# Cross-attention and feed-forward block on 8 cores: a new order of the work on every engine, with VectorE's two low parts of tile 0 side by side

## Chip, cores and metric

One Trainium2 chip, all 8 cores. Each core computes one of the 8 batch elements; the cores exchange nothing. The metric is the device time of the slowest core in microseconds (us).

## What is computed

Per core: 56 query rows of width 128, and a context of 1500 rows of width 128. The query is normalised, attends with 16 heads of width 64 to the context plus one "null" key, and the result goes through Wo and a second norm. Then a feed-forward part follows whose weights are rounded to -1, 0, 1 and whose activations are rounded to 8 bits.

```
q = stable_layernorm(layernorm(x), g_in) @ Wq;  k, v = split(context @ Wkv)
k, v = [null_k, k], [null_v, v]
attn = softmax(q * SCALE @ k.T)
x = x + stable_layernorm((attn @ v) @ Wo, g_out)
x = x + bitlinear(silu(bitlinear(y, w_gate)) * bitlinear(y, w_up), w_down),  y = layernorm(x)
```

## The kernel before

**Tiles and stages.** The kernel never forms k or v. It multiplies each head's query with Wk (`queries`, `key_queries`; four pieces of heads, `qk_hi` and `qk_lo`) and scores the 16 x 56 = 896 (head, row) pairs directly against the context. The 896 rows are 7 tiles of 128. A tile t goes through these steps:

- TensorE, `score_tile(t)`: 3 banks of up to 512 keys; each bank is three matmuls of float32 high and low parts. The banks of even and odd tiles alternate in `scores`, so tile t waits for the exponentials of tile t-2.
- VectorE, `maxima(t)`: the row maximum (L645) and `neg_max` (L656, L660). Tiles 0 and 1 are done bank by bank.
- ScalarE, `exp(t, n)` (L479), then the float16 high parts of banks 0 and 1, `first_high_parts(t)` (L490). VectorE makes the high part of bank 2, `last_high_part(t)` (L676).
- Low parts (exact value minus high part): VectorE for bank 1 (and bank 0 of tile 0), L685; GpSimd for banks 0 and 2, L404.
- SyncE: three DMA transposes per tile (L345), one for each bank, into `pT`. They are called T1 to T18 below, three for each of tiles 0 to 5; each waits for its high and its low part. Tile 6 is "turned" on TensorE instead (`turn`, L940), and ScalarE and VectorE take its high and low parts from there (`turned_high`, `turned_low`).
- TensorE, `context_sum(t)`: 36 matmuls of 128x128 (L1007 to L1009), 12 for each bank, into bank `attn`; every one waits for its transpose. `spread_sums(t)` (L960) spreads the inverse row sums, and VectorE drains the sum with `drain_attn(t)` (L710).
- `values_of` (L1030) and `project` (L1043) turn finished heads into the output; four groups.

**The context's parts.** `square_total` (TensorE, L977) adds ScalarE's sums of squares; VectorE's `context_square` (L633) and GpSimd's `context_root` (L385) make a scale, GpSimd's `high_context(n)` (L391, three) and VectorE's `low_context(n)` (L639, three) the float16 parts that `context_sum` multiplies with.

**Order.** Nothing is scheduled by a tool: each engine runs a list written by hand, in that order, and waits on semaphores. Behind the last `project`, VectorE runs a serial tail of norm, quantisation and feed-forward (from L802), in which the other engines do short pieces. TensorE is kept busy there with dummy matmuls (L885).

Of the kernel before, what the change touches and what calls it, by code (L numbers as in the profile page):

```python
# [5 lines left out]
ALU = mybir.AluOpType  # L6
# [51 lines left out]
GROUPS = ((0, 2), (2, 4), (4, 6), (6, 7))  # L58
READY = [0] + [t1 * P // (2 * N) * 2 for _, t1 in GROUPS]
# [17 lines left out]
def build(nc, a, out):  # L77

    with ExitStack() as stack:
# [71 lines left out]
        inv_rows = sb("inv_rows", [P, TILES, P])  # L151
# [77 lines left out]
        inv_rows_ready = sem("inv_rows_ready")  # L229
# [89 lines left out]
        attn_bank = [attn[:]] * (TILES - 1) + [scores[:, 3]]  # L319
# [7 lines left out]

        pairs_ready = [h // 2 for h in READY]

# [45 lines left out]
        def _(pool):  # L375
# [37 lines left out]
            def round_weights(k):  # L413
                pool.wait_ge(weights_scale, 1)
                pool.tensor_scalar(ffn[:, k, :], ffn[:, k, :], wscale[:, k:k + 1], ROUND, ALU.mult, ALU.add
                                   ).then_inc(weights_step, 1)
                pool.wait_ge(weights_step, k + 1)
                pool.tensor_scalar(ffn[:, k, :], ffn[:, k, :], -ROUND, 1.0, ALU.add, ALU.mult
                                   ).then_inc(weights_rounded, 1)
# [25 lines left out]
        def _(act):  # L445
# [47 lines left out]

            def turned_high(t, b):
# [4 lines left out]
            def repeat_inverses(t):  # L499
                act.wait_ge(inv_ready, t + 1)  # L500
                nc.scalar.activation(inv_rows[:, t, :], ones[:], ACT.Copy, scale=inv_sum[:, t:t + 1]
                                     ).then_inc(inv_rows_ready, 1)

            def copy_spread(t):
                act.wait_ge(inv_spread, t + 1)
                if t >= 2:
                    act.wait_ge(attn_drained, t - 1)
                nc.scalar.copy(spread[:, t % 2, :], side[:, 0:P]).then_inc(spread_copied, 1)

            def copy_null_output():  # L510
                act.wait_ge(null_out_filled, 1)
                nc.scalar.copy(null_out[:], side[0:H, P:P + D]).then_inc(null_out_ready, 1)
# [6 lines left out]
            def copy_values(g):  # L519
                pairs = slice(pairs_ready[g], pairs_ready[g + 1])  # L520
                act.wait_ge(values_filled, g + 1)
                nc.scalar.copy(values[:, pairs, :], values_bank[g][:, pairs, :]).then_inc(values_ready, 1)

# [16 lines left out]
            exp(1, 0)  # L540
            first_high_parts(1)
            high_queries(3)
            repeat_inverses(0)
            for t in range(2, TILES - 1):
                exp(t, 0)
                first_high_parts(t)
                repeat_inverses(t - 1)
                copy_spread(t - 2)
                if t == 2:
                    copy_null_output()  # L550
# [4 lines left out]
            repeat_inverses(5)  # L555
# [4 lines left out]
            repeat_inverses(TILES - 1)  # L560
            copy_spread(5)
            copy_nulls()
            copy_values(1)
            copy_spread(6)
            copy_values(2)
            copy_values(3)

# [13 lines left out]
        def _(dve):  # L581
# [66 lines left out]
            def low_maximum(t):  # L648
                dve.wait_ge(maxima_found, maxes(t) - 1)
                dve.tensor_tensor(low_neg[:, t:t + 1], part_neg[:, t, 0:1], part_neg[:, t, 1:2], ALU.min  # L650
# [18 lines left out]

            def last_high_part(t):  # L670
                i = t % HALVES
                dve.wait_ge(pads_cleared, 1)
                dve.wait_ge(exp_done, exps(t, BANKS - 1))
                if t >= HALVES:
                    dve.wait_ge(pT_landed[i][BANKS - 1], 16 * landings(t - HALVES))
                dve.tensor_copy(halves[:, i, BANKS - 1, 0, :], probs[:, t % PROBS, (BANKS - 1) * BANK:]  # L676
                                ).then_inc(hi_ready, 1)
# [27 lines left out]
            def drain_attn(t):  # L705
                if t == 0:
                    dve.wait_ge(inv_ctx_ready, 1)
                dve.wait_ge(spread_copied, t + 1)
                dve.wait_ge(attn_ready, t + 1)
                dve.scalar_tensor_tensor(attnT[:, rows_of(t)], attn_bank[t][:, 0:P], inv_ctx[:],  # L710
# [460 lines left out]
```

## Time and profile before

| | |
|---|---|
| median of 3 runs | 74.01 us (73.64 to 74.3) |
| the profiled execution | 73.77 us |
| its span (first to last instruction, slowest core, core 2) | 72.2 us |
| spans of the 8 cores | 70.8 to 72.2 us |
| granted TensorE clock, core 2 | 0.998 of full speed |
| TensorE matmul busy | 59.9 us, 83% |
| VectorE busy | 47.9 us, 66% |
| ScalarE busy | 33.5 us, 46% |
| GpSimd busy | 27.3 us, 38% |
| chain that ended last, by engine | TensorE 33%, DMA 18%, VectorE 12%, SyncE's queue 10%, ScalarE 9% |

A busy share is an average over stages. All times below are from the start of the span of core 2, unless a group says otherwise. In a timeline row the columns are start, duration (from the first start to the last end where a row has several, "x2"), engine, line, operation, output<-inputs, and in brackets the idle time of the engine before it with what ended it. 1.5 us of the execution's time lie around the span.

### The profile page before, as it was taken

The numbers are of one execution on the slowest core, as the hardware profiler recorded it, in microseconds if no ns is written. First come the engines' busy times: TensorE is split into PE (matmuls) and PEld (weight loads), VectorE is DVE, ScalarE is ACT, GpSimd is POOL, SyncE is SP. The second block draws the span as 40 slices with busy tenths as digits, with TensorE's granted clock in tenths as the row PEclk, the third lists the DMA queues.
The fourth block names the chain that finished last, engine by engine and source line by source line (L and its number), as shares of the span: only waits on it lengthen the run. The fifth ranks groups of instructions, "written<-read, shape, count | busy, mean of one in ns | idle before, by whom it ended". The sixth has DMA issues, their size and how long they took to land.

```text
span 72.2 us, 1866 instructions; the slowest of 8 cores (70.8 to 72.2 us)
## 1 busy us (share of the span) xinstructions
PE 59.9 (83%) x554; PEld 49.3 (68%) x554; DVE 47.9 (66%) x122; ACT 33.5 (46%) x70; POOL 27.3 (38%) x40
## 2 busy tenths in 40 slices
PE   1999879999399879985998699689899999919650
PEld 1774657788387778866967589469789968707430
DVE  0341394588879999999899657866701268866840
ACT  2500361644999696048982881598131073004010
POOL 3430000006804997927677544251198202130000
PEclk9999999999999999999999999999999999999999
DMA  0689999989205972999909999909960000000000
GB/s 0 142 166 265 336 267 290 361 285 323 105 0 115 173 147 47 174 187 178 79 10 281 199 178 194 170 2 194 184 129 16 7 0 0 0 0 0 0 9 16
DMA packets 20570, 9.44 MB, mean 131 GB/s; under 512 B 19233, under 2 KB 19408, under 8 KB 20560
## 3 DMA queue, kind: packets, MB, share of 16 engines
q1 hardware_dynamic: 20560, 9.32, 65.4%
q8 instruction: 5, 0.08, 0.7%
q14 instruction: 5, 0.04, 0.2%
HBM read 4.56 MB, written 0.03 MB: 64 GB/s over the span
## 4 chain that ended last, share of the span: by engine, by line
PE 33%; DMA 18%; DVE 12%; SPq 10%; ACT 9%; issue 8%; POOL 5%; DVEq 1%; ACTq 0%; POOLq 0%
DMA ctxT<-in_ctxT 9%; SPq L345 9%; DMA pT<-halves 8%; ACT probs L479 5%; PE scores L925 4%; PE scores L1043 3%; PE scores L926 3%; PE scores L927 3%; PE attn L1007 3%; ACT halves L490 3%; DVE part_neg L645 2%; POOL halves L404 2%; PE attn L1009 2%; PE attn L1008 2%; PE scores L940 2%
## 5 line engine op out<-in xcount | busy, mean ns | idle before, releaser
L404 POOL TENSOR_TENSOR halves<-probs,halves 128x512 f16<-128x512 f32 x11 | 14.7, 1334 | 11.0 <-DVE halves L676 8.9
L1007 PE MATMUL attn<-pT,ctx_parts 128*128 128x128 f16 x72 | 12.6, 219 | 2.8 <-DMA pT<-halves 1.1
L479 ACT ACTIVATE probs<-scores,neg_max 128x1501 f32<-128x1501 f32 (+2 forms) x11 | 11.6, 1057 | 5.6 <-DVE neg_max L656 4.1
L885 PE MATMUL attn<-ones 128*128 128x256 bf16 x80 | 12.1, 318 | 1.5 <-DVE ones L727 1.5
L645 DVE TENSOR_REDUCE part_neg<-scores 128x1 f32<-128x1501 f32 (+2 forms) x11 | 12.4, 1145 | 1.3 <-PE scores L930 1.3
L1009 PE MATMUL attn<-pT,ctx_parts 128*128 128x128 f16 x72 | 12.6, 219 | 0.0
L1008 PE MATMUL attn<-pT,ctx_parts 128*128 128x128 f16 x72 | 12.6, 219 | 0.0
L885 PEld LDWEIGHTS attn<-ones 128*128 128x128 bf16 x80 | 8.7, 113 | 3.9 <-issue 1.9
L1007 PEld LDWEIGHTS attn<-pT,ctx_parts 128*128 128x128 f16 x72 | 7.0, 98 | 3.9 <-issue 3.9
L925 PE MATMUL scores<-ctxT_hi,qk_hi 128*128 128x512 f32 (+1 forms) x21 | 9.0, 428 | 0.7 <-DVE qk_lo L624 0.5
L926 PE MATMUL scores<-ctxT_lo,qk_hi 128*128 128x512 f32 (+1 forms) x21 | 8.2, 389 | 0.0
L927 PE MATMUL scores<-ctxT_hi,qk_lo 128*128 128x512 f32 (+1 forms) x21 | 8.1, 388 | 0.0
L1008 PEld LDWEIGHTS attn<-pT,ctx_parts 128*128 128x128 f16 x72 | 7.0, 98 | 0.0
L1009 PEld LDWEIGHTS attn<-pT,ctx_parts 128*128 128x128 f16 x72 | 7.0, 98 | 0.0
L490 ACT CAST halves<-probs 128x1024 f16<-128x1024 f32 x6 | 6.3, 1046 | 0.8 <-ACT probs L479 0.6
L925 PEld LDWEIGHTS scores<-ctxT_hi,qk_hi 128*128 128x128 f32 x21 | 4.0, 189 | 1.8 <-issue 1.1
L385 POOL TENSOR_TENSOR ctx_scale<-ctx_square,minus_half 128x1 f32<-128x1 f32 x1 | 0.6, 565 | 11.8 <-DVE ctx_square L633 11.8
L685 DVE TENSOR_TENSOR halves<-probs,halves 128x512 f16<-128x512 f32 x7 | 4.8, 683 | 0.4 <-ACT halves L490 0.4
L381 POOL TENSOR_TENSOR rstd<-var_eps,minus_half 56x1 f32<-56x1 f32 x3 | 1.7, 553 | 8.0 <-DVE var_eps L813 4.5
L710 DVE SCALAR_TENSOR_TENSOR attnT<-attn,inv_ctx,spread 128x128 f32<-128x128 f32 x6 | 2.0, 340 | 3.8 <-PE attn L1009 3.8
L927 PEld LDWEIGHTS scores<-ctxT_hi,qk_lo 128*128 128x128 f32 x21 | 3.9, 188 | 0.8
L926 PEld LDWEIGHTS scores<-ctxT_lo,qk_hi 128*128 128x128 f32 x21 | 4.0, 189 | 0.5
(155 smaller groups left out, 111.9 us busy)
## 6 DMA issues: line engine op xcount, KB each, us to landing
ctx<-in_ctx SPq DMA_DIRECT2D x1, 768.0 KB, 10.6
ffn<-in_ffn SPq DMA_DIRECT2D x1, 768.0 KB, 14.0
wo_nulls<-in_wo SPq DMA_DIRECT2D x1, 528.0 KB, 12.6
ctxT<-in_ctxT SPq DMA_DIRECT2D x1, 512.0 KB, 6.7
wqk<-in_wqk SPq DMA_DIRECT2D x1, 512.0 KB, 7.9
wv<-in_wv SPq DMA_DIRECT2D x1, 512.0 KB, 11.2
head<-in_wqk SPq DMA_DIRECT2D x1, 288.0 KB, 3.8
pT<-halves SPq DMA_TRANSPOSE x18, 3.5
```

Of the source, the lines that this page charges most:

```text
L345: sp.dma_start_transpose(pT[:, b, :, :, rows_of(t)].rearrange("p h c n -> p (h c) n"), halves[:, i, b, :, :].rearrange("p h n -> p (h n)") ...
L404: pool.tensor_tensor(halves[:, i, b, 1, :], probs[:, t % PROBS, b * BANK:(b + 1) * BANK], halves[:, i, b, 0, :], ALU.subtract).then_inc(lo ...
L479: nc.scalar.activation(probs[:, t % PROBS, b0 * BANK:c1], score_span(t, (b0, b1)), ACT.Exp, bias=neg_max[:, t:t + 1], accum_out=part_sum[: ...
L490: nc.scalar.copy(halves[:, i, 0:BANKS - 1, 0, :], probs[:, t % PROBS, 0:(BANKS - 1) * BANK].rearrange("p (b n) -> p b n", n=BANK)).then_in ...
L645: dve.tensor_reduce(part_neg[:, t, n:n + 1], score_span(t, (b0, b1)), AX.X, ALU.max, negate=True).then_inc(maxima_found, 1)
L885: nc.tensor.matmul(bank[:, 0:2 * P], warm[:, 0:P], warm, start=True, stop=True)
L925: nc.tensor.matmul(dst, qk_hi[:, rows], ctxT_hi[:, keys], start=True, stop=False)
L926: nc.tensor.matmul(dst, qk_hi[:, rows], ctxT_lo[:, keys], start=False, stop=False)
L927: last = nc.tensor.matmul(dst, qk_lo[:, rows], ctxT_hi[:, keys], start=False, stop=True)
L1007: nc.tensor.matmul(dst, ctx_parts[:, 0, c, :], pT[:, b, 0, i, rows], start=(c == 0), stop=False)
L1008: nc.tensor.matmul(dst, ctx_parts[:, 0, c, :], pT[:, b, 1, i, rows], start=False, stop=False)
L1009: last = nc.tensor.matmul(dst, ctx_parts[:, 1, c, :], pT[:, b, 0, i, rows], start=False, stop=(c == CHUNKS - 1))
```

## The change

The computation and nearly all instructions stay; their order and their engines change.

- **TensorE**: `square_total` stands one score bank earlier; bank 0 of tile 2 stands between `queries(2)` and `key_queries(2)`; `null_output` moves from behind `score_tile(4)` to ahead of `score_tile(3)` and into bank `attn`; the sum of tile 6 goes ahead of that of tile 5 (`SUMS`, `PLACE`), and the groups of heads follow; two thirds of sum 4 stand between the turns of tile 6; sum 3 goes to another bank. `spread_sums` reads `inv_sum` broadcast instead of ScalarE's 128 columns of copies.
- **VectorE**: `last_high_part` leaves it; `low_context(0)` stands ahead of tile 0's low parts, which now stand side by side, and `low_context(1)` ahead of `maxima(2)`; `drain_attn(0)` stands ahead of low part (2,1); the weights' last step leaves it; `context_square` stands ahead of the third maximum of tile 0.
- **ScalarE**: gets `last_high_part` for tiles 0 to 5 and `whole_weights` (three casts), loses `repeat_inverses` (seven).
- **GpSimd**: its three `high_context` stand together, ahead of every low part.

```diff
-GROUPS = ((0, 2), (2, 4), (4, 6), (6, 7))
+SUMS = tuple(range(TILES - 2)) + (TILES - 1, TILES - 2)
+PLACE = tuple(SUMS.index(t) for t in range(TILES))
+GROUPS = (((0, 1), 2), ((2, 3), 4), ((4, 7), 6), ((5, 6), 7))
...
-        attn_bank = [attn[:]] * (TILES - 1) + [scores[:, 3]]
+        attn_bank = [attn[:]] * 3 + [scores[:, 3], attn[:]] * 2
...
-            high_context(0)
-            high_context(1)
+            for n in range(BANKS):
+                high_context(n)
             for t in range(TILES):
                 for b in POOL_BANKS[t]:
                     low_part(t, b)
-                if t == 0:
-                    high_context(2)
...
+            def last_high_part(t):
+                i = t % HALVES
+                act.wait_ge(pads_cleared, 1)
+                act.wait_ge(exp_done, exps(t, BANKS - 1))
+                if t >= HALVES:
+                    act.wait_ge(pT_landed[i][BANKS - 1], 16 * landings(t - HALVES))
+                nc.scalar.copy(halves[:, i, BANKS - 1, 0, :], probs[:, t % PROBS, (BANKS - 1) * BANK:]
+                               ).then_inc(hi_ready, 1)
...
             exp(1, 0)
+            last_high_part(0)
             first_high_parts(1)
             high_queries(3)
-            repeat_inverses(0)
+            copy_null_output()
+            last_high_part(1)
             for t in range(2, TILES - 1):
                 exp(t, 0)
                 first_high_parts(t)
-                repeat_inverses(t - 1)
+                last_high_part(t)
                 copy_spread(t - 2)
...
+            low_context(0)
             low_part(0, 0)
+            low_part(0, 1)
             high_queries(2)
             low_queries(2)
-            low_part(0, 1)
-            last_high_part(0)
+            low_context(1)
             sum_rows(0)
             invert_sums(0)
             maxima(2)
-            low_context(0)
-            low_context(1)
             low_queries(3)
-            last_high_part(1)
             low_part(1, 1)
             invert_sums(1)
             low_context(2)
             invert_scale()
             maxima(3)
             for t in range(2, TILES - 1):
-                last_high_part(t)
+                if t == 2:
+                    drain_attn(0)
                 low_part(t, 1)
...
-            score_tile(1, (0, 1))
+            score_tile(1, (0,))
             square_total()
-            score_tile(1, (2,))
+            score_tile(1, (1, 2))
             queries(2)
+            score_tile(2, (0,))
             key_queries(2)
             key_queries(3)
-            score_tile(2)
+            score_tile(2, (1, 2))
+            null_output()
             score_tile(3)
             context_sum(0, (0, 1))
             spread_sums(0)
             score_tile(4)
-            null_output()
             context_sum(0, (2,))
```

VectorE, from neg_max of tile 1 (L660) to the reciprocals of tile 0, before (`halves` are the parts of the exponentials, L685 low and L676 high):

```order
L660 TENSOR_SCALAR neg_max<-part_neg,low_neg 128x1 [waits maxima_found,low_neg_ready]
L685 TENSOR_TENSOR halves<-probs,halves 128x512 [waits first_hi_ready]
L619 CAST qk_hi<-attn 128x112 [waits qk_filled]
L624 TENSOR_TENSOR qk_lo<-attn,qk_hi 128x112 [waits qk_hi_ready_2]
L685 TENSOR_TENSOR halves<-probs,halves 128x512 [waits first_hi_ready]
L676 CAST halves<-probs 128x512 [waits pads_cleared,exp_done]
L695 TENSOR_REDUCE row_sum<-part_sum 128x1 [waits exp_done]
L703 RECIPROCAL inv_sum<-row_sum 128x1 [waits sum_found]
L645 TENSOR_REDUCE part_neg<-scores 128x1 [waits scores_ready]
```

And the same place of VectorE in the changed kernel (L669 is neg_max, L648 a context low part, L654 the maximum):

```order
L669 TENSOR_SCALAR neg_max<-part_neg,low_neg 128x1 [waits maxima_found,low_neg_ready]
L648 SCALAR_TENSOR_TENSOR ctx_parts<-ctx,ctx_scale,ctx_parts 128x512 [waits ctx_hi_ready]
L685 TENSOR_TENSOR halves<-probs,halves 128x512 [waits first_hi_ready] x2
L628 CAST qk_hi<-attn 128x112 [waits qk_filled]
L633 TENSOR_TENSOR qk_lo<-attn,qk_hi 128x112 [waits qk_hi_ready_2]
L648 SCALAR_TENSOR_TENSOR ctx_parts<-ctx,ctx_scale,ctx_parts 128x512 [waits ctx_hi_ready]
L695 TENSOR_REDUCE row_sum<-part_sum 128x1 [waits exp_done]
L703 RECIPROCAL inv_sum<-row_sum 128x1 [waits sum_found]
L654 TENSOR_REDUCE part_neg<-scores 128x1 [waits scores_ready]
```

Two context low parts have moved ahead of the maximum of tile 2, and the cast has gone.

TensorE around the turns of tile 6 in the changed kernel (L942 a turn; L1012 the first matmul of a third of sum 4, whose transposes are `pT_landed_1_0` and `_1_1`):

```order
L1012 MATMUL attn<-pT,ctx_parts 128x128 [waits attn_drained,pT_landed_1_0]
...
L942 MATMUL scores<-identity,probs 128x128 [waits pads_cleared,exp_done]
L942 MATMUL scores<-identity,probs 128x128 x3
L1012 MATMUL attn<-pT,ctx_parts 128x128 [waits attn_drained,pT_landed_1_1]
...
L942 MATMUL scores<-identity,probs 128x128 [waits pads_cleared,exp_done]
L942 MATMUL scores<-identity,probs 128x128 x3
```

Before, the three turns (L940) stood together, with nothing between them that waits for a DMA, and sum 4 began behind them:

```order
L940 MATMUL scores<-identity,probs 128x128 [waits pads_cleared,exp_done]
L940 MATMUL scores<-identity,probs 128x128 x3
L940 MATMUL scores<-identity,probs 128x128 [waits pads_cleared,exp_done]
L940 MATMUL scores<-identity,probs 128x128 x3
L960 MATMUL side<-identity,inv_rows 128x128 [waits spread_copied,inv_rows_ready]
L1007 MATMUL attn<-pT,ctx_parts 128x128 [waits attn_drained,pT_landed_1_0]
```

A turn now has a third of sum 4, and with it a transpose's landing, ahead of it.

## Rows read from the trace of the kernel before

**Rows 1.** The page, busy share of the 16 DMA engines in 40 slices.

```profile
DMA  0689999989205972999909999909960000000000
```

**Rows 2.** Chain of waits in order of time: start us, us, what.

```profile
15.89 0.34 PE attn L977 x4
...
27.28 1.24 SPq L345
...
31.66 1.26 SPq L345
...
34.51 5.94 DMA pT<-halves
...
43.73 1.73 DVE part_neg L645
...
48.35 0.63 PE scores L940 x4
```

**Rows 3.** Timeline of VectorE (DVE).

```profile
15.51 0.66 DVE L645 TENSOR_REDUCE part_neg<-scores 128x1 f32<-128x477 f32 x1
16.34 0.21 DVE L660 TENSOR_SCALAR neg_max<-part_neg,low_neg 128x1 f32<-128x1 f32 x1 [0.18 <-DVE part_neg L645]
...
22.84 1.72 DVE L645 TENSOR_REDUCE part_neg<-scores 128x1 f32<-128x1501 f32 x1
...
24.77 1.41 DVE L639 SCALAR_TENSOR_TENSOR ctx_parts<-ctx,ctx_scale,ctx_parts 128x512 f16<-128x512 f32 x2
...
26.52 0.97 DVE L676 CAST halves<-probs 128x512 f16<-128x512 f32 x1
...
28.09 1.58 DVE L639 SCALAR_TENSOR_TENSOR ctx_parts<-ctx,ctx_scale,ctx_parts 128x512 f16<-128x512 f32 x1
...
29.66 1.70 DVE L645 TENSOR_REDUCE part_neg<-scores 128x1 f32<-128x1501 f32 x1
...
31.63 0.43 DVE L676 CAST halves<-probs 128x512 f16<-128x512 f32 x1
```

**Rows 4.** Timeline of TensorE (PE), matmuls.

```profile
29.49 1.92 PE L968 MATMUL side<-wo_nulls 128*16 128x128 f32 x16
...
33.23 0.22 PE L1007 MATMUL attn<-pT,ctx_parts 128*128 128x128 f16 x1 [0.93 <-DVE attnT L710]
...
40.58 0.22 PE L1007 MATMUL attn<-pT,ctx_parts 128*128 128x128 f16 x1 [0.66 <-DMA pT<-halves]
...
46.89 0.63 PE L940 MATMUL scores<-identity,probs 128*128 128x128 f32 x4 [0.71 <-ACT probs L479]
...
55.07 0.22 PE L1007 MATMUL scores<-pT,ctx_parts 128*128 128x128 f16 x1
...
57.17 0.45 PE L1030 MATMUL scores<-attnT,wv 128*64 128x56 f32 x8
```

**Rows 5.** Timeline of GpSimd (POOL).

```profile
17.47 2.04 POOL L391 TENSOR_TENSOR ctx_parts<-ctx,ctx_scale 128x512 f16<-128x512 f32 x2
...
25.53 1.68 POOL L404 TENSOR_TENSOR halves<-probs,halves 128x512 f16<-128x512 f32 x1
...
29.67 1.15 POOL L404 TENSOR_TENSOR halves<-probs,halves 128x512 f16<-128x512 f32 x1
```

**Rows 6.** Timeline of ScalarE (ACT).

```profile
15.07 0.19 ACT L454 ACTIVATION_READ_ACCUMULATOR squares<-ctxT 128x1 f32 x1
...
33.67 1.05 ACT L490 CAST halves<-probs 128x1024 f16<-128x1024 f32 x1 [0.20 <-ACT probs L479]
```

**Rows 7.** DMA queues from 34.8 to 37.8: packets, MB, share of 16 engines.

```profile
q8 instruction: 1, 0.02, 4.0%
```

**Rows 8.** T14: duration ns, start us, and its us to landing.

```profile
L345 SPq DMA_TRANSPOSE pT<-halves x1: 1255/1255/1255, 43.4 to 43.4; - x1
...
DMA to landing us min/median/max: 5.9/5.9/5.9
```

**Rows 9.** T14 on core 7, issued at 42.8: us to landing.

```profile
DMA to landing us min/median/max: 3.3/3.3/3.3
```

More of the change, by code:

```diff
@@ L326, in build @@
         hT_bank = (side, scores[:, 0])
-        pairs_ready = [h // 2 for h in READY]
+        group_pairs = [slice(p0, p1 + 1, p1 - p0) for (p0, p1), _ in GROUPS]
         block = stack.enter_context(nc.Block())
@@ L519, in copy_values, with whole_weights @@
             def copy_values(g):
-                pairs = slice(pairs_ready[g], pairs_ready[g + 1])
+                pairs = group_pairs[g]
                 act.wait_ge(values_filled, g + 1)
                 nc.scalar.copy(values[:, pairs, :], values_bank[g][:, pairs, :]).then_inc(values_ready, 1)
+            def whole_weights(k):
+                act.wait_ge(weights_rounded, k + 1)
+                nc.scalar.activation(ffn_q[:, k, :], ffn[:, k, :], ACT.Copy, bias=-ROUND).then_inc(weights_ready, 1)
             act.wait_ge(constants_set, 2)
@@ L749, in _ @@
             low_queries(1)
-            maxima(0)
+            maximum(0, 0)
+            maximum(0, 1)
+            low_maximum(0)
             context_square()
+            maximum(0, 2)
+            row_maximum(0)
             maximum(1, 0)
@@ L798, in _ @@
                                      ALU.mult, ALU.mult)])
+            drain_attn(6)
+            drain_attn(5)
             dve.wait_ge(o_filled, 1)
@@ L1023, in values_of @@
                     pe.wait_ge(turned_lo_ready, turns(TILES - 1, 0))
-                h0, h1 = READY[g], READY[g + 1]
-                pairs = [((h0 + 1 - e) // 2, (h1 + 1 - e) // 2) for e in range(2)]
-                pe.wait_ge(attn_drained, GROUPS[g][1])
-                for e, (p0, p1) in enumerate(pairs):
-                    for p in range(p0, p1):
+                pairs, sums = GROUPS[g]
+                pe.wait_ge(attn_drained, sums)
+                for p in pairs:
+                    for e in range(2):
                         h = 2 * p + e
@@ L1041, in project @@
                 pe.wait_ge(values_ready, g + 1)
-                for p in range(pairs_ready[g], pairs_ready[g + 1]):
+                for p in GROUPS[g][0]:
                     last = nc.tensor.matmul(output, values[:, p, :], wo[:, p, :],
-                                            start=(p == 0), stop=(p == PAIRS - 1))
+                                            start=(p == 0), stop=(p == GROUPS[-1][0][-1]))
                 if g == len(GROUPS) - 1:
@@ L1085, in _ @@
             values_of(0)
-            for b in range(BANKS):
-                turn(TILES - 1, b)
+            context_sum(4, (0,))
+            turn(TILES - 1, 0)
+            context_sum(4, (1,))
+            turn(TILES - 1, 1)
+            turn(TILES - 1, 2)
             spread_sums(4)
-            context_sum(4)
+            context_sum(4, (2,))
             weight_total()
             values_of(1)
+            spread_sums(6)
+            context_sum(6)
             project(0)
```

95 lines of the change are left out of this document (39 added, 56 removed).

## Prediction

> **What bounds the kernel now.** I read the page's DMA line first. From the first transposes on, the 16 DMA engines are full, but two slices of the middle are empty [rows 1]. So I followed the chain of waits through the middle. It is the row of 18 DMA transposes (T1 to T18, three for each of tiles 0 to 5) that SyncE issues from L345. T4 starts at 27.28, T7 at 31.66 and T9 at 34.51 [rows 2]. T9 lands 5.94 us later, at 40.45, and only then can TensorE take the last third of tile 2's context sum; it had waited 0.66 us for it [rows 2, 4]. Behind that third stands the score tile 6, then VectorE's maximum of tile 6 at 43.73, the exponentials, and the second and third turn of tile 6, which end at 48.98 [rows 2]. From there TensorE works nearly without a gap to the last sum's end at 57.17, and some 2.5 us later VectorE takes over with a serial tail that the change leaves alone [rows 4]. So the end moves only if TensorE's program from the turns on starts earlier or gets shorter.
>
> What feeds the transposes is VectorE. Between neg_max(1) and the maximum of tile 2 (22.84) it makes tile 0's low parts; after that come two low parts of the context, and T4 waits for GpSimd's low part of 25.53, itself stretched to 1.68 us [rows 3, 5]. VectorE's high part of tile 1 took 0.97 us, and the third context low part 1.58 us; the same high part takes 0.43 us at 31.63 when GpSimd is idle, and GpSimd's low part 1.15 us when VectorE leaves it alone [rows 3, 5]. The two block each other. SBUF — State Buffer, section "SBUF: two separate sides" of the Trainium skill, calls this an exclusive lock held for a whole instruction; by that rule, which the rows bear out, an operation is paid as "wait for the other's end, then its own time".
>
> **The change, head.** (1) square_total moves one score bank ahead. Its input, ScalarE's second sum, is read out by 15.26 [rows 6]; the two products take 0.34 in the chain [rows 2], and with the ways to TensorE and VectorE, which no row prices (bounds 0.1 and 0.5, I take 0.3), ctx_square is done near 16.0. The third maximum of tile 0 stood at 15.51 and now stands behind it, so neg_max(0) goes from 16.34 to about 16.9, +0.5 [rows 3]. The query copies that follow wait for TensorE, so only +0.4 is left at ScalarE's exp(1), and nothing at neg_max(1). (2) GpSimd's ctx_scale comes 0.5 earlier and its three high parts (2.04 for two, so 3.1) run from about 17.0 to 20.1 in one piece [rows 5]. VectorE's context low part 0 now stands first behind neg_max(1); it starts when GpSimd's third high part is done, 20.1, and takes 0.7 (1.41 for two) [rows 3]. The two low parts of tile 0 (0.6 each: what is left of 26.52 to 28.09 behind the high part's 0.9) end near 21.95; T1 and T2 come 0.4 later, with ScalarE's halves. Context low part 1 adds 0.7; the high part goes away (0.35, now ScalarE's). So maximum 2 moves from 22.84 to about 23.7, +0.9, and exp(2) with it [rows 3]. (3) From there the order pays back. Before, 22.84 to 29.66 held two context low parts, the blocked high part (0.9) and the third low part (1.5). Now it is maximum 1.8, low queries 0.4, low part (1,1) behind GpSimd's (start 27.05, 0.6), one context low part 0.7 and the reciprocals: maximum 3 at 28.5 instead of 29.66, -1.15 [rows 3].
>
> (4) ScalarE's new high part of 128x512: no such row. Bounds: half of the 1.05 us of the 128x1024 cast, 0.52, and the whole [rows 6]; I take 0.55. A tile then costs it about 3.5 us, against 4.2 us for three issues of SyncE (1.4 apart, T7 to T9 [rows 2]), so it is covered; if it cost 1.05, ScalarE at 4.0 would still be. The repeated inverses (7) and VectorE's six high parts and ffn_q go away, each off the path, so nothing for them. (5) T4 no longer waits for a low part at 25.53 but follows T3 and comes at 26.1; T5 waits for low part (1,1), 27.75; T6 29.15, T7 30.55 (-1.1). T8 needs low part (2,1), which now stands behind drain(0). That waits for TensorE's third of sum 0, and null_output (1.85 us, at 29.49) has gone from ahead of that third to ahead of score tile 3 [rows 4]. The third ends near 31.3, the drain 31.7, T8 32.4, T9 33.85: -0.65. Sum 1 starts at 31.85 instead of 33.23 (its 0.93 us wait for the drain is gone), -1.35 [rows 4].
>
> (6) The empty slices. In 34.8 to 37.8, where the transposes hang, the only other traffic is one packet of the instruction queue [rows 7]. T7, T8 and T9 land late through it. TensorE is then at the end of sum 1. If the fetch belongs to a place in TensorE's program, the whole pause moves with sum 1: -1.35 for T9's landing, score tile 6 and exp(6). If it is tied to T9's issue, -0.65. I take -1.35, since a fetch goes by instructions executed. Runtime: NRT & Kernel Launch, "Instruction fetch mechanics", of the Trainium skill says fetches come in 16 KiB blocks over the sequencer's own DMA queue and are hidden; by its being hidden the pause would have another cause and the lead would be anything from 0 to 1.35.
>
> **The change, tail.** Two thirds of sum 4 go between the turns, ahead of the first of which TensorE idles 0.71 us [rows 4]. But they wait for T13 and T14, and T14 is the one held by the second pause: issued at 43.4, landing 5.9 later, 49.3 [rows 8]. If it is held again with the lead of 1.35, it lands at 47.95. What TensorE then still owes up to the last sum's end: a third of a sum 0.7 (55.07 to 57.17 is one sum, 2.1), two turns 1.26, and all that ran from 48.98 to 57.17 (8.2) but for the two thirds already done (1.4) and some 0.2 us of waits [rows 2, 4]. That is 8.55, so 56.5 instead of 57.17: -0.7. The swap of sums 5 and 6 puts the same TensorE work in another order; it covers the ScalarE and VectorE halves of the turned tile with nothing lost (they need about 2 us behind the turns, and third 2 of sum 4, weight_total and values take 1.6, a wait of 0.1 at most), and takes away the late landing of T18. The weights' last step on ScalarE is three casts of 0.6 us behind copies that wait for the two sums anyway; the feed-forward part needs them only after VectorE's serial tail has begun. I give the swap -0.1 (bounds 0 and -0.2). Sum: 73.77 of the profiled execution - 0.7 - 0.1 = 73.0 us. The median of the runs shown is 74.01, 0.24 above; I keep 73.0.
>
> **Rivals.** A: T14 is not held. On core 7 its twin lands after 3.3 us [rows 9]. Then turn 1 follows by 46.8, the last third of sum 4 starts between 48.2 and 48.8, and the last sum ends near 55.1: -2.0, 71.8 us. For it: core 7's row; against it: the slowest core decides. B: the lead is eaten. The pause comes with T9 and the drain ahead of low part (2,1) delays the transposes; lead 0.65 at T9, and 47.95 becomes 48.65. Then 48.65 + 8.55 = 57.2, as before: 73.8 us. C, slower: T14's landing becomes the head of the queue. Turns 1 and 2, which today wait for no DMA, now stand behind it on TensorE, and behind them ScalarE's and VectorE's halves of tile 6. From 48.65 on each 0.1 us of landing is 0.1 us of time; if T14 lands where it does now plus the 0.4 us that T1 and T2 start later, 49.7, the end is 1.05 later: 74.9 us. For it: T1 and T2 do start later and TensorE has a new wait of 0.3 us ahead of bank 1; against it: T4 gains 1.2 us. About 1% (0.74 us) is what a measurement of this kernel can tell from no change.
>
> **How the numbers follow.** Forecast 0.37, A 0.25, B 0.20, C 0.18. The forecast's own range is 72.4 to 73.5 (lead between 1.35 and 1.0, and T15 held less). The range reaches from A's middle to half way into C: 71.7 to 74.6. Faster by over 1% is all of A and somewhat over half of the forecast's cases, 0.46; within 1% the rest of them and B with a part of C, 0.34; slower 0.20.
>
> **What would show it.** Maximum 2 near 23.7 and maximum 3 near 28.5; T4 near 26.1, T7 near 30.6, T8 behind drain(0); sum 1 near 31.9; the pause of the DMA engines starting near 33.9 and T9 landing near 39.1; exp(6) near 44.6; TensorE waiting for T14 ahead of its third; the last sum ending near 56.5, and the same 15 us behind it. Wrong would make it: maximum 2 later than 24.3; ScalarE's cast over 1 us; a lower granted clock of TensorE behind its new waits; or a pause at another place.

## The result, and the profile after

| | before | changed kernel |
|---|---|---|
| median of the runs, us | 73.83 (73.02 to 74.3) | 79.94 (79.87 to 82.13) |
| profiled execution, us | 73.77 | 82.13 |
| span of its slowest core, us | 72.2 (core 2) | 79.5 (core 7) |

The change makes the kernel slower: 1.087 times the time of before, 95% interval 1.069 to 1.105, some 6.4 us. The forecast was 73.0 us. Some executions run longer on a part of the cores, the profiled one of the changed kernel (82.13) among them, so every ratio here and below compares only executions without that, while the medians in us are over all of them and can lie otherwise. Core 7 of the profiled execution is shown, and core 4 (span 75.3) beside it where the two differ.

First the head, which on core 7 came almost as predicted. VectorE's timeline on core 7 of the changed kernel (columns as in [rows 3], whose rows it answers; L642 ctx_square, L654 the maximum, L685 a low part of tile 1, L711 a drain):

```profile
15.76 0.16 DVE L642 TENSOR_SCALAR ctx_square<-attn 128x1 f32<-128x1 f32 x1 [0.48 <-PE attn L978]
...
16.69 0.22 DVE L669 TENSOR_SCALAR neg_max<-part_neg,low_neg 128x1 f32<-128x1 f32 x1 [0.18 <-DVE part_neg L654]
...
23.62 1.72 DVE L654 TENSOR_REDUCE part_neg<-scores 128x1 f32<-128x1501 f32 x1
...
25.97 1.50 DVE L685 TENSOR_TENSOR halves<-probs,halves 128x512 f16<-128x512 f32 x1
...
28.19 1.70 DVE L654 TENSOR_REDUCE part_neg<-scores 128x1 f32<-128x1501 f32 x1
...
31.51 0.35 DVE L711 SCALAR_TENSOR_TENSOR attnT<-attn,inv_ctx,spread 128x128 f32<-128x128 f32 x1 [1.37 <-PE attn L1014]
```

The maxima of tiles 2 and 3 stand at 23.62 and 28.19 (forecast 23.7 and 28.5, before 22.84 and 29.66). The drain ahead of T8 blocks VectorE for 1.37 us, as expected. Transposes T4, T7, T8 and T9 are issued at 25.89, 31.31, 32.70 and 34.11 (forecast 26.1, 30.6, 32.4, 33.9).

TensorE's timeline on core 7 (answers [rows 4]; L1012 is a sum, L942 a turn of tile 6, L1047 the values' product with Wo):

```profile
32.12 0.22 PE L1012 MATMUL attn<-pT,ctx_parts 128*128 128x128 f16 x1 [0.60 <-DVE attnT L711]
...
48.52 0.22 PE L1012 MATMUL attn<-pT,ctx_parts 128*128 128x128 f16 x1 [2.23 <-DMA pT<-halves]
...
49.50 1.92 PE L942 MATMUL scores<-identity,probs 128*128 128x128 f32 x8
...
63.88 1.07 PE L1047 MATMUL scores<-wo_nulls,values 128*56 128x128 f32 x4 [4.46 <-ACT values L526]
...
66.51 5.02 PE L887 MATMUL attn<-ones 128*128 128x256 bf16 x32
```

Sum 1 starts at 32.12 (forecast 31.85). TensorE waits 2.23 us for T14, which was issued at 42.63 and lands at 48.4 (forecast 47.95):

```profile
L346 SPq DMA_TRANSPOSE pT<-halves x1: 1246/1246/1246, 42.6 to 42.6; - x1
...
DMA to landing us min/median/max: 5.8/5.8/5.8
```

The new thing is the row at 63.88: a wait of 4.46 us for ScalarE's copy of the values, which no step of the prediction had. The same product and the 32 filler matmuls behind it in the kernel before, core 2, without a wait:

```profile
58.13 0.61 PE L1043 MATMUL scores<-wo_nulls,values 128*56 128x128 f32 x4
...
59.61 3.67 PE L885 MATMUL attn<-ones 128*128 128x256 bf16 x32
```

Two timelines explain the wait. GpSimd's (L416 and L419 are the two steps that round a third of the feed-forward weights), ahead of which stand the same steps of the kernel before on core 2:

```profile
52.17 0.69 POOL L415 TENSOR_SCALAR ffn<-ffn,wscale 128x512 f32<-128x512 f32 x1 [3.09 <-DVE wscale L723]
53.02 0.62 POOL L418 TENSOR_SCALAR ffn<-ffn 128x512 f32<-128x512 f32 x1 [0.16 <-POOL ffn L415]
```

The changed kernel, core 7:

```profile
54.70 2.00 POOL L416 TENSOR_SCALAR ffn<-ffn,wscale 128x512 f32<-128x512 f32 x1 [6.85 <-DVE wscale L724]
56.86 1.94 POOL L419 TENSOR_SCALAR ffn<-ffn 128x512 f32<-128x512 f32 x1 [0.16 <-POOL ffn L416]
...
65.01 1.93 POOL L419 TENSOR_SCALAR ffn<-ffn 128x512 f32<-128x512 f32 x1 [0.16 <-POOL ffn L416]
```

And ScalarE's on core 7 (L499 its new high part, L530 a cast of the weights, L526 a copy of the values):

```profile
22.43 0.61 ACT L499 CAST halves<-probs 128x512 f16<-128x512 f32 x1
...
58.89 0.63 ACT L530 ACTIVATE ffn_q<-ffn 128x512 bf16<-128x512 f32 x1 [2.12 <-POOL ffn L419]
...
62.96 0.63 ACT L530 ACTIVATE ffn_q<-ffn 128x512 bf16<-128x512 f32 x1 [3.44 <-POOL ffn L419]
63.50 0.39 ACT L526 COPY values<-scores 128x112 f32<-128x112 f32 x2
```

Each of GpSimd's six instructions takes three times as long as before, 11.8 us in all instead of 3.9. Two of ScalarE's casts stand ahead of the last two copies of the values in its program, and the second waits for GpSimd's fourth instruction. So TensorE, which has the last sum done at about 58.3, stands until 63.88. On core 4 the same wait ends at 60.68 and is 3.40 us long; all eight cores have it, with 1.8 to 4.8 us. On core 7 the granted clock falls behind both new waits. By windows of core 7 (columns: window, length, busy us and count of PE, PEld, DVE, ACT, POOL, granted clock, share of DMA, GB/s):

```profile
48.00:50.00 2.00, 1.48 (x15) 1.51 (x16) 0.25 (x1) 0.00 (x0) 0.00 (x0) 0.71 0.99 203
50.00:52.00 2.00, 2.00 (x14) 1.94 (x13) 0.00 (x0) 0.23 (x2) 0.00 (x0) 0.50 1.03 195
62.00:64.00 2.00, 0.12 (x1) 0.15 (x2) 0.00 (x0) 0.92 (x3) 2.00 (x2) 0.62 0.00 0
64.00:66.00 2.00, 2.00 (x9) 1.31 (x10) 0.00 (x0) 0.00 (x0) 1.84 (x2) 0.50 0.00 0
```

At 0.50, the lower level of 1.2 GHz, two turns take 1.92 us instead of 1.27, and the 32 filler matmuls, which begin at that level, 5.02 us instead of 3.67.

### The profile page after: what moved, and what is told of

The parts are those of the page before. It is cut to its first block, busy times and chain, and to the rows that moved or that the text cites. A ratio compares the mean times of both kernels' runs of the same rounds, so it can differ in the third digit from the quotient of the medians.

```text
span 79.5 us, 1858 instructions; the slowest of 8 cores (75.3 to 79.5 us)
## 1 busy us (share of the span) xinstructions
PE 62.9 (79%) x554; PEld 51.3 (65%) x554; DVE 43.3 (55%) x115; ACT 36.0 (45%) x72; POOL 33.6 (42%) x40
## 4 chain that ended last, share of the span: by engine, by line
PE 22%; SPq 19%; DMA 15%; DVE 11%; issue 10%; POOL 10%; ACT 8%; DVEq 1%; ACTq 0%; POOLq 0%
SPq L346 17%; DMA ctxT<-in_ctxT 8%; DMA pT<-halves 7%; PE attn L887 6%; POOL ffn L416 5%; POOL ffn L419 5%; PE scores L1047 3%; ACT squares L453 2%; DVE part_neg L654 2%; PE scores L942 2%; DVE halves L685 2%; PE scores L927 2%; ACT probs L478 2%; ACT halves L489 1%; PE side L896 1%
## 5 line engine op out<-in xcount | busy, mean ns | idle before, releaser
L405 POOL TENSOR_TENSOR halves<-probs,halves 128x512 f16<-128x512 f32 x11 | 13.5, 1246 | 7.1 <-ACT halves L489 3.6
L1012 PE MATMUL attn<-pT,ctx_parts 128*128 128x128 f16 x60 | 11.2, 227 | 4.0 <-DMA pT<-halves 3.4
L654 DVE TENSOR_REDUCE part_neg<-scores 128x1 f32<-128x1501 f32 (+2 forms) x11 | 12.4, 1145 | 1.8 <-PE scores L932 1.8
L1014 PE MATMUL attn<-pT,ctx_parts 128*128 128x128 f16 x60 | 11.2, 226 | 0.0
L1013 PE MATMUL attn<-pT,ctx_parts 128*128 128x128 f16 x60 | 11.2, 226 | 0.0
L1012 PEld LDWEIGHTS attn<-pT,ctx_parts 128*128 128x128 f16 x60 | 6.3, 105 | 4.8 <-issue 4.7
L416 POOL TENSOR_SCALAR ffn<-ffn,wscale 128x512 f32<-128x512 f32 x3 | 6.0, 2002 | 6.8 <-DVE wscale L724 6.8
L1047 PE MATMUL scores<-wo_nulls,values 128*56 128x128 f32 x16 | 3.4, 353 | 4.5 <-ACT values L526 4.5
L1013 PEld LDWEIGHTS attn<-pT,ctx_parts 128*128 128x128 f16 x60 | 6.1, 102 | 0.1
L1014 PEld LDWEIGHTS attn<-pT,ctx_parts 128*128 128x128 f16 x60 | 6.1, 102 | 0.0
L419 POOL TENSOR_SCALAR ffn<-ffn 128x512 f32<-128x512 f32 x3 | 5.8, 1933 | 0.5 <-POOL ffn L416 0.5
L685 DVE TENSOR_TENSOR halves<-probs,halves 128x512 f16<-128x512 f32 x7 | 5.8, 847 | 0.0
L530 ACT ACTIVATE ffn_q<-ffn 128x512 bf16<-128x512 f32 x3 | 1.9, 629 | 8.7 <-POOL ffn L419 8.7
L1047 PEld LDWEIGHTS scores<-wo_nulls,values 128*56 128x56 f32 x16 | 2.2, 167 | 5.0 <-issue 4.9
## 6 DMA issues: line engine op xcount, KB each, us to landing
wv<-in_wv SPq DMA_DIRECT2D x1, 512.0 KB, 11.8
```

What stands on the lines that cost most here:

```text
L405: pool.tensor_tensor(halves[:, i, b, 1, :], probs[:, t % PROBS, b * BANK:(b + 1) * BANK], halves[:, i, b, 0, :], ALU.subtract).then_inc(lo ...
L419: pool.tensor_scalar(ffn[:, k, :], ffn[:, k, :], 1.0, ROUND, ALU.min, ALU.add).then_inc(weights_rounded, 1)
L654: dve.tensor_reduce(part_neg[:, t, n:n + 1], score_span(t, (b0, b1)), AX.X, ALU.max, negate=True).then_inc(maxima_found, 1)
L1012: nc.tensor.matmul(dst, ctx_parts[:, 0, c, :], pT[:, b, 0, i, rows], start=(c == 0), stop=False)
L1013: nc.tensor.matmul(dst, ctx_parts[:, 0, c, :], pT[:, b, 1, i, rows], start=False, stop=False)
L1014: last = nc.tensor.matmul(dst, ctx_parts[:, 1, c, :], pT[:, b, 0, i, rows], start=False, stop=(c == CHUNKS - 1))
```

## The experiments

Theory W: the slow rounding on GpSimd and the casts ahead of the copies cost the time. Theory H: the new head, the split turns and the wait for T14 cost it. Every ratio is to the kernel before, measured beside the run; runs of different experiments are compared by their ratios, not by their microseconds. e3, e4 and e9 change the changed kernel itself; e5 to e8 and e10 to e12 are built on e1, the changed kernel with the rounding of before.

### 1. The rounding of before (e1)

```diff
-  pool.tensor_scalar(ffn[:, k, :], ffn[:, k, :], wscale[:, k:k + 1], -1.0, ALU.mult, ALU.max
+  pool.tensor_scalar(ffn[:, k, :], ffn[:, k, :], wscale[:, k:k + 1], ROUND, ALU.mult, ALU.add
...
-  pool.tensor_scalar(ffn[:, k, :], ffn[:, k, :], 1.0, ROUND, ALU.min, ALU.add
+  pool.tensor_scalar(ffn[:, k, :], ffn[:, k, :], -ROUND, 1.0, ALU.add, ALU.mult
...
-  whole_weights(0) ... whole_weights(2)
+  dve.tensor_scalar(ffn_q[:], ffn[:], 1.0, -1.0, ALU.min, ALU.max)
```

> The changed kernel with one part undone: GpSimd rounds the weights by multiply-add and add-multiply as before, VectorE clamps them in one instruction behind tile 5's drain, and ScalarE casts none. Theory W (the rounding is the cost): GpSimd's two instructions per third are back at about 0.69 and 0.62 us from 2.00 and 1.93, nothing of ScalarE's stands ahead of the last two copies of the values, and TensorE's first sum of the values starts within 1 us of ScalarE's part of the last context sum; the time falls from 79.9 to 73.5 to 75.5 us. Theory H (the head, the turns of tile 6 and the wait for T14 are the cost, with the lower granted clock behind it): the time stays at 78 us or more, and TensorE's wait ahead of the values' sum goes to another releaser of the same size.

Measured: 74.31 us, ratio 1.006 (1.000 to 1.011). W holds, and H falls as the main cause: by the two ratios this part alone is 0.081 of the time of before, some 6.0 us of the 6.4. The ratio of the changed kernel is known to 0.018 (1.3 us) either way, so that size is rough; but what is left without this part is at most the 0.011 of e1's own interval. GpSimd's instructions are back at 0.70 and 0.62 us. The wait of the split turns stays: seven cores wait 0.6 to 2.1 us for T14, core 2 waits 1.64 us for T15.

### 2. The new rounding alone (e2)

The reverse edit, made in the kernel before.

> The kernel before with one part of the change alone: GpSimd multiplies and takes the maximum with -1, then the minimum with 1 and adds the rounding constant, and ScalarE casts the three thirds, two of them ahead of the last two copies of the values. Theory W: GpSimd's six instructions take 2.0 and 1.9 us each (11.8 us in all from 54 us on, against 3.9), the copies wait for the second third, and the time rises by 3.5 to 5.5 us over before, to 77.5 to 79.5. Theory H: the slow instructions end under VectorE's serial tail and the time stays within 1.5 us of before.

Measured: 78.46 us, ratio 1.074 (1.068 to 1.081), 5.4 us. TensorE's row in it, core 5:

```profile
59.66 1.07 PE L1048 MATMUL scores<-wo_nulls,values 128*56 128x128 f32 x4 [3.22 <-ACT values L522]
```

With the order of before and all its other waits, the same wait and the same low clock (the matmuls at 1.07 us instead of 0.61) appear.

### 3. The casts behind the copies (e3)

```diff
-            whole_weights(0)
-            whole_weights(1)
             copy_values(2)
             copy_values(3)
+            whole_weights(0)
+            whole_weights(1)
```

> The changed kernel with ScalarE's first two casts of the weights moved behind the last copy of the values; the slow rounding on GpSimd stays. If the cost is ScalarE's order (copies queued behind casts that wait for GpSimd), TensorE's wait of 4.5 us ahead of the values' sum falls under 1 us and the time to about 75.5 to 76.5. If GpSimd's length is a cost of its own, the last third is rounded at about 67 us whatever ScalarE does, the feed-forward matmuls wait for ScalarE's last cast, and the time stays at 77 to 79. Theory H: no change, 79 to 80.

Measured: 78.75 us, ratio 1.076 (1.068 to 1.084). The wait on TensorE ahead of the values is gone, yet at most a little comes back: 0.8 us by the two ratios, whose intervals overlap. The expectation's second case holds in its time, but not for the reason given there. VectorE's timeline, core 1 (L824 applies the second norm), and GpSimd's below it (L382 the root it waits for):

```profile
62.23 0.34 DVE L821 SCALAR_TENSOR_TENSOR z<-scores,moments,signed_gain 56x128 f32<-56x128 f32 x1
66.75 0.34 DVE L824 SCALAR_TENSOR_TENSOR x<-z,rstd,xin 56x128 f32<-56x128 f32 x1 [4.18 <-POOL rstd L382]
```

```profile
64.19 1.93 POOL L419 TENSOR_SCALAR ffn<-ffn 128x512 f32<-128x512 f32 x1 [0.16 <-POOL ffn L416]
66.08 0.56 POOL L382 TENSOR_TENSOR rstd<-var_eps,minus_half 56x1 f32<-56x1 f32 x1
```

The norm's root is GpSimd's work too, and it queues behind the last rounding. So the 11.8 us block a second chain, which ends last once the first is out of the way: VectorE's serial tail waits 4.18 us for GpSimd here, and 3.3 to 4.9 us on the eight cores. TensorE idles 6.01 us behind that chain, and its next 20 fillers run at the lower clock (core 1):

```profile
69.27 0.32 PE L1113 MATMUL side<-identity,z 56*128 56x56 f32 x1 [6.01 <-DVE z L843]
...
71.03 4.13 PE L887 MATMUL attn<-ones 128*128 128x256 bf16 x20
```

On core 7 of the changed kernel the same 20 take 2.36 us, so some 1.8 us of what the moved casts give back are lost again there.

### 4. The same values by another pairing (e4)

```diff
-  ... wscale[:, k:k + 1], -1.0, ALU.mult, ALU.max
+  ... wscale[:, k:k + 1], ROUND, ALU.mult, ALU.add
...
-  ... 1.0, ROUND, ALU.min, ALU.add
+  ... ROUND - 1.0, ROUND + 1.0, ALU.max, ALU.min
```

> The changed kernel with the four operations paired otherwise on GpSimd and the same values out: the first instruction multiplies and adds the rounding constant, the second clamps from below and from above; ScalarE's casts as they are. If a maximum or minimum makes the whole instruction slow, the first takes 0.69 us and the second 1.9 to 2.0 (8 us in six instead of 11.8): the second third is ready about 2.6 us earlier and the time is 77 to 78. If each maximum or minimum adds its own 1.3 us, the second takes 3.2 us, the sum is what it was, and the time stays at 79.5 to 80.5. Theory H: 79.5 to 80.5 whatever the durations are.

Measured: 76.90 us (before beside it 72.97; no interval, as the four executions spread from 75.43 to 77.67). Groups by line of this kernel:

```profile
L419 POOL TENSOR_SCALAR ffn<-ffn 128x512 f32<-128x512 f32 x3 | 5.8, 1919 | 0.5 <-POOL ffn L416 0.5
...
L416 POOL TENSOR_SCALAR ffn<-ffn,wscale 128x512 f32<-128x512 f32 x3 | 2.1, 693 | 5.6 <-DVE wscale L724 5.4
```

Multiply and add: 0.69 us. Maximum and minimum in one instruction: 1.92 us, no more than one of them beside an addition (1.93) or a multiplication (2.00). The price is per instruction, once it holds a maximum or a minimum. The first case of the expectation holds, and the time is a little under its 77.

### 5. The slow rounding with the turns together (e9)

```diff
-            context_sum(4, (0,))
             turn(TILES - 1, 0)
-            context_sum(4, (1,))
             turn(TILES - 1, 1)
             turn(TILES - 1, 2)
             spread_sums(4)
-            context_sum(4, (2,))
+            context_sum(4)
```

> The changed kernel, slow rounding and casts ahead of the copies included, with the three turns of tile 6 together ahead of sum 4 as before. It asks what the 1.5 us are by which the changed kernel (79.9) is over the kernel before with the new rounding alone (e2, 78.5). If the wait for T14 delays VectorE's scales of the weights, and with them the start of GpSimd's 11.8 us (50.5 in e2, 52.4 to 54.7 in the changed kernel), GpSimd starts by 51.5 us and the time is 77.6 to 78.8. If the 1.5 us are the head's or sum 5's, the time stays at 79.3 to 80.5.

Measured: 77.67 us, ratio 1.064 (1.059 to 1.069). GpSimd's first rounding starts earlier, on the slowest core at

```profile
50.28 2.00 POOL L416 TENSOR_SCALAR ffn<-ffn,wscale 128x512 f32<-128x512 f32 x1 [3.64 <-DVE wscale L724]
```

and on all eight between 49.59 and 51.18, against 50.23 to 54.70 in the changed kernel, where cores 6 and 7, the two that waited for T14, are the latest. The scales of the weights come from VectorE behind its halves of tile 6 and its drain of sum 4, and so behind TensorE's wait for T14 or T15. The wait inside the split turns thus costs with the slow rounding behind it: 1.7 us by the two ratios, a likely size and no more, as the interval of the changed kernel begins where that of e9 ends.

### 6. The turns together, with the rounding of before (e5), and one third between (e6)

e5 is e1 with the edit of run e9. e6 is e1 with sum 4's first third ahead of turn 0 and the other two behind the turns.

> The changed kernel with the rounding of before (as e1) and with the old place of the turns of tile 6: all three ahead of sum 4. Theory T (the wait for T14 between the turns costs time): TensorE's wait for T14 of 1.4 to 2.1 us ahead of sum 4's second third is gone or falls under 1 us, because three turns and their 3 us of work stand ahead of it; ScalarE reads turn 1 about 2 us earlier, and the time is 0.4 to 1.2 us under e1. If the wait is only moved (T15 ends it instead), sum 4 ends where it did and the time is within 0.3 us of e1.

Measured: 73.70 us, ratio 0.996 (0.991 to 1.001). The wait is gone on all cores, and the time is 0.7 us below e1 by the ratios; the two intervals just overlap, so the gain is likely, not shown. Against the kernel before, too, the interval includes no change.

> As e5, but sum 4's first third, which needs T13 alone, stays ahead of turn 0; thirds 1 and 2 follow the turns. Theory T: 0.2 to 0.7 us under e5, because 0.7 us of matmuls fill TensorE's wait of 0.71 us for the exponentials ahead of turn 0 that stands there in before; that puts it at or under the kernel before. If turn 0 is reached later by as much as the third takes, e6 equals e5 within 0.2 us.

Measured: 74.06 us, ratio 1.003 (0.999 to 1.007). A miss: no gain over e5, rather 0.5 us more, within the two intervals; seven of the eight cores wait 0.4 to 0.9 us for T14 or T15 again.

### 7. The drain back behind the low part (e7)

```diff
-                if t == 2:
-                    drain_attn(0)
                 low_part(t, 1)
                 invert_sums(t)
-                if t > 2:
-                    drain_attn(t - 2)
+                drain_attn(t - 2)
```

> As e6, with VectorE's drain of sum 0 back behind tile 2's low part, as before. The prediction held that the drain ahead of the low part blocks VectorE for 1.37 us and so delays T8. If that matters on the path, T8 is issued up to 1.4 us earlier, and the time is 0.2 to 1.0 us under e6. If the pause of the DMA engines absorbs it, within 0.2 us. If sum 1 is held for its drain and everything behind it moves, 0.3 to 1 us over e6.

Measured: 74.01 us, ratio 1.002 (0.997 to 1.007), against e6 no difference. The 1.37 us for which VectorE is blocked ahead of T8 are worth nothing that these intervals, some 0.4 us either way, can show.

### 8. More fillers (e8)

The profile of e1 showed a loss in the last part. Core 4 of e1, the timeline of TensorE (L1112 turns the quantised rows, L886 are fillers), and two windows:

```profile
63.12 0.24 PE L1112 MATMUL side<-identity,z 56*128 56x56 f32 x1 [1.40 <-DVE z L842]
...
64.56 3.77 PE L886 MATMUL attn<-ones 128*128 128x256 bf16 x20
68.27 0.33 PE L1122 MATMUL side<-identity,hidden 56*128 56x56 f32 x2
```

```profile
62.00:64.00 2.00, 0.41 (x3) 0.34 (x4) 1.39 (x8) 0.00 (x0) 0.55 (x1) 1.00 0.00 0
64.00:66.00 2.00, 2.00 (x10) 1.08 (x9) 1.34 (x5) 0.83 (x2) 0.00 (x0) 0.52 0.00 0
```

TensorE does nearly nothing in 62 to 64, its granted clock is at 0.52 in the window behind, and the 20 fillers take 3.77 us instead of 2.36, so that the turns of the hidden part come late. From ScalarE's silu to VectorE's last turned part (hqT) that is 4.6 us on four of the cores (0 to 2 and 4) and 3.84 on the others.

```diff
-WARM, WARM_X, WARM_Q, WARM_K, WARM_NORM, WARM_HIDDEN = 22, 3, 3, 8, 32, 20
+WARM, WARM_X, WARM_Q, WARM_K, WARM_NORM, WARM_HIDDEN = 22, 3, 3, 8, 38, 20
```

> As e6, with 38 instead of 32 filler matmuls of TensorE under VectorE's first normalisation chain. In e1's profile three of the five cores read showed a granted clock of 0.5 to 0.7 in 64 to 68 us, behind 1.40 us in which TensorE did nothing (before: 1.06 us and a granted clock of 1.00), and the fillers ahead of the hidden turns took 3.8 us instead of 2.36. If that idle time brings the lower clock, the granted clock in 64 to 68 us is 1.00 on all cores and the time is 0.3 to 0.9 us under e6. If not, no difference beyond 0.2 us.

Measured: 73.77 us, ratio 0.996 (0.991 to 1.000), e6 having 1.003. TensorE's idle time there falls from 1.40 to 0.73 us, and the stretch takes 3.84 us on all eight cores. The intervals of e6 and e8 overlap a little, so the 0.5 us in time are likely, not shown; that the clock stays up is shown in the profile.

### 9. A stop on VectorE that moves with the instruction count (e10, e12)

In e1, core 3, the timeline of VectorE behind the last matmul has a gap:

```profile
58.45 0.17 DVE L810 BATCH_NORM_AGGREGATE moments<-stats 56x2 f32<-56x6 f32 x1
58.93 0.15 DVE L812 RECIPROCAL inv_size<-size 56x1 f32<-56x1 f32 x1 [0.30 <-DVE moments L810]
```

The kernel before has none at this place (core 3, same columns):

```profile
59.41 0.17 DVE L809 BATCH_NORM_AGGREGATE moments<-stats 56x2 f32<-56x6 f32 x1
59.51 0.16 DVE L811 RECIPROCAL inv_size<-size 56x1 f32<-56x1 f32 x1
```

inv_size does not need moments, so nothing in the computation asks for a wait. In the changed kernel the gap (0.33) stands one instruction later. Counted in VectorE's records of the trace, waits included, it lies in every case between the 187th and the 188th; in before that place is the wait for a context sum, in e10 it comes between tile 5's drain and the clamp of the weights, ahead of the chain. In e10 and e12 ten or two memsets of one spare column each stand ahead of tile 5's drain, where VectorE waits 2.4 us anyway, both on the base of e5:

```diff
             drain_attn(6)
+            for i in range(10):
+                dve.memset(spare[:, i:i + 1], 0.0)
             drain_attn(5)
```

> As e5 (rounding and turns of before in the changed kernel), with ten one-column memsets on VectorE ahead of tile 5's drain, where it waits 2.4 us for TensorE. In the changed kernel and in e1 to e8 VectorE stands still for 0.3 us between its 187th and 188th record whatever stands there (ahead of inv_size in e1, a step later in the changed kernel), inside the chain that sets the end; in before its 187th record lies in a wait. If the place in the instruction stream makes the stop, the chain from the first row_max to ScalarE's silu is 5.62 us as in before instead of 5.95 on every core, and the time 0.2 to 0.5 us under e5. If the stop belongs to the instructions themselves, it stays and the time is within 0.2 us of e5.

Measured: 71.76 us, ratio 0.984 (0.981 to 0.987). More than the 0.2 to 0.5 us expected. The chain from row_max (the first instruction of VectorE's serial tail) to silu takes 5.61 us on all eight cores instead of 5.95, and silu to hqT 3.84 on all eight.

> As e10 with two memsets instead of ten. If the stop hangs on VectorE's 188th record, it now stands two records earlier, ahead of the aggregate of the statistics instead of ahead of inv_size, and is still inside the chain: first row_max to silu stays at 5.9 to 6.0 us on every core, and the time is that of e5 (0.99 to 1.00 of before). If memsets helped e10 in another way, the chain is 5.62 us here too and the time is e10's, 0.98 of before.

Measured: 73.63 us, ratio 0.996 (0.992 to 1.000), the time of e5. The gap is there, two records earlier (timeline of VectorE, core 7):

```profile
59.25 0.14 DVE L811 TENSOR_SCALAR eps_max<-row_max 56x1 f32<-56x1 f32 x1
59.68 0.17 DVE L813 BATCH_NORM_AGGREGATE moments<-stats 56x2 f32<-56x6 f32 x1 [0.30 <-DVE eps_max L811]
```

So the stop belongs to the place in the instruction stream. Within 1.2 us of its start the only DMA traffic is one packet of an instruction queue (DMA queues of e1, core 3, in 58.0 to 60.0; columns as in [rows 7]):

```profile
q14 instruction: 1, 0.01, 1.7%
```

In e10 the packet moves with the stop: on core 0 it starts at 55.68 instead of 59.55 in e1, each time 0.6 us after VectorE goes on. That the stop is a wait for instructions fits this, but no run shows it.

The stop lengthens the chain by 0.34 us; e10 is 0.9 us below e5 and e12. The rest fits the clock, but was not measured by itself: with the stop in place TensorE idles 1.40 us in e5 and 1.37 in e12, and 3 of 8 cores fall to the lower level in each, without it 1.05 us (as before, 1.06) and none does.

### 10. Both together (e11)

e10 with the 38 fillers of e8.

> As e10 with 38 fillers instead of 32 as in e8. The best of what the runs suggest: granted clock 1.00 behind the first chain on all cores (3 of 8 cores of e5 took 4.6 us from silu to the last turned hidden part where the others took 3.84) and no stop on VectorE: 0.98 to 0.995 of the kernel before. If the slowest core is set by something else in most executions, equal to e10 within 0.2 us.

Measured: 73.06 us, ratio 0.988 (0.983 to 0.992). No better than e10: once the stop is moved, 32 fillers are enough. The chain from row_max to silu is 5.61 or 5.62 us here too, but the twelve executions spread from 71.52 to 73.55 us, the five of e10 only from 71.61 to 71.84. Why was not found, and it is a reason to take e10's median with care.

## Why the prediction was wrong

**The head: right on the core shown.** On core 7 steps (1) to (5) hold within 0.3 us for VectorE's maxima and for sum 1, and within 0.8 for the transposes. ScalarE's high part took 0.61 us (0.55 taken, bounds 0.52 to 1.05).

**Step (6), the pause: the times came, the reason did not hold.** On core 7 T9 was issued at 34.11 and landed 5.1 us later, at 39.2 (forecast 39.1), and exp(6) starts at 44.74 (forecast 44.6). But the forecast was worked out from core 2 of before, where T9 landed latest of all eight cores (40.45). By the medians of eight cores the change issues T9 0.7 us earlier (34.7 to 34.0) and it lands 0.7 us earlier (39.5 to 38.7), exp(6) starts 0.9 us earlier, and the packet of the instruction queue comes 1.2 us earlier (35.8 to 34.5). So the landing went with T9's issue, the -0.65 that the prediction set aside, and not with TensorE's program, the -1.35 that it took; that 39.1 was met on core 7 is luck. In e2, whose head is that of before, T9 lands at 38.9 by the median, so one execution differs from another by nearly as much. What makes the pause was not tried.

**The tail up to the last sum: the mechanism right where T14 was held, sizes off.** In the changed kernel T14 was held on cores 6 and 7 (in e1 on seven), on core 7 to 48.4 instead of 47.95. On five others it landed in time and T15 was held, so that TensorE waited 1.4 to 2.4 us ahead of sum 4's last third, at 49.1 to 49.8; core 2 had no such wait. In e1, core 4, the wait ends at 47.51 and the last sum 8.1 us later, at 55.6 (forecast 8.55 behind it, 56.5). In the changed kernel's core 7 it took 9.8 us, since the clock fell behind the wait; the prediction named that as a way to be wrong and gave it no price.

**The step that failed** is the sentence on the weights' last step: "three casts of 0.6 us behind copies that wait for the two sums anyway; the feed-forward part needs them only after VectorE's serial tail has begun", costed at nothing. It is wrong in three ways. The casts (0.63 us, right) stand ahead of two of the copies, not behind them. What they wait for, GpSimd's two steps, had changed their operations, and this was not priced at all: 0.69 and 0.62 became 2.00 and 1.93. And GpSimd's end does matter to VectorE's serial tail, because the root of its norm stands behind the rounding; in the changed kernel the copies came later still, and in e3, with the casts out of their way, VectorE waits 4.18 us for that root. Together 5.4 us (e2) to 6.0 us (e1). The section on the change and its diff leave out the two edited lines of GpSimd's rounding (they stand in section 1 of the experiments), and so they got neither a price nor bounds.

**"The same 15 us behind it": wrong by 1.1 us**, hidden under the large miss. In e1, core 4, the first row_max comes 1.55 us earlier than in before (58.24 against 59.79), and VectorE's last instruction only 0.42 earlier (69.63 against 70.05): 0.34 us went to the stop on VectorE, 0.8 to the lower clock. This goes the way of the 1.006 that e1 gave where the forecast had 0.99, but it does not account for all of it: these two executions (73.31 and 73.77 us) would give 0.994, and the rest stays open.

**The rivals.** C, slower, had T14's landing as the head of the queue: the wait is real, and moving it away is worth a likely 0.7 us (e1 to e5) or, with the slow rounding behind it, some 1.7 (the changed kernel to e9). But it is not what made the kernel slower by itself: with the wait in place and the rounding undone (e1) the kernel is at 1.006. A came on core 2 alone: where T14 was not held, T15 was, on five of the six. B had the smaller lead at T9 right by the medians (0.7 against its 0.65), but in e1 the last sum still ended 1.5 us earlier than before (55.6 against 57.17), and the lead was eaten behind it.

A part of the change is worth having: e10, the changed kernel with the rounding of before, the turns together and VectorE's stop moved out of its serial tail, takes 71.76 us against 72.92 (ratio 0.984) and beats both kernels, by less than a fiftieth; e5, the same without the moved stop, is at 0.996 and not clear of the kernel before.

## What to carry to other kernels

When a diff swaps an arithmetic operation inside an instruction of the same shape, price it as a new instruction, and then look at everything behind it on its engine, small instructions of later stages among them. An order on a waiting engine is read in its own program, not in the order in which the inputs are expected to come: ScalarE's casts looked harmless and stood ahead of what TensorE needed. And where a serial chain sets the end, a few instructions more or less ahead of it can move a stop of 0.3 us into it or out of it, and with it TensorE's idle time and clock: compare the chain's length before and after, not only its start. Last, a forecast read from one core of one trace is checked against all cores of the next: core 7 met the times of T9 and exp(6), while the eight cores together did not bear out the reason.

## What the hardware showed unexpectedly

- GpSimd, 128x512 in float32, two operations in one instruction: multiply and add 0.69, add and multiply 0.62, multiply and maximum 2.00, minimum and addition 1.93, maximum and minimum 1.92 us. VectorE does minimum and maximum over 128x1536 in 0.96 us (L799 in e1), where GpSimd took 1.92 for a third of that.
- VectorE stops for 0.29 to 0.33 us at a fixed place of its instruction stream, on all eight cores, with a packet of an instruction queue behind it. The Trainium skill (Runtime: NRT & Kernel Launch, "Instruction fetch mechanics") says that instructions come in blocks over a queue of the sequencer's own and that the cost of crossing a block's boundary is mostly hidden. The packet agrees. If the stop is such a crossing, which no run here shows, it is not hidden inside a chain of short dependent instructions (5.93 us in e12 against 5.61 in e10).
- TensorE's granted clock fell to 0.50 behind waits of 2.23, 3.22, 3.40 and 4.46 us, and on 3 to 5 of 8 cores behind 1.40 us (e1, e5, e6, e7). Behind 1.05 us (before and e10) it stayed at 1.00. But it also stayed at 1.00 behind 2.12 us (e1, core 4, 47 to 49) and 2.47 us (the changed kernel, core 6). The length of one idle stretch does not tell alone; what else decides was not tried.
